# Six extra bf16 products of 512 columns ahead of each group in the two plain-sum passes of a graph network

### What does this kernel compute?

```python
# third layer (both ends and self loops), cut
edge_emb = ea @ W_edge + b_edge
agg = jax.ops.segment_sum(x[ei[1]] + edge_emb, ei[0], num_segments=n)
h1 = relu(batchnorm(agg @ W1 + b1));  return h1 @ W2 + b2
# fourth layer, cut
messages = (nodeFeatures @ W + b)[src] + (edgeFeatures @ We + be)
return jax.nn.relu(jax.ops.segment_sum(messages, dst, num_segments=n))
```

### What was edited?

Ahead of each group's products TensorE runs six bf16 products of 128 x 512 with the identity, three into each of the group's two banks. The group's own products start their accumulation afresh and overwrite what the readers of the banks use. The wait for the sums of four groups earlier now stands ahead of the six products; the waits for the marks and the gathers stand behind them.

```diff
         def tensor(e):
             for g in range(GROUPS):
+                if g >= 4:
+                    e.wait_ge(k.s_sum, GT * (p0 + g - 3))
+
+                for i in range(6):
+                    e.matmul(k.psum[g % 4 * 2 + i % 2], k.ident_b[:, :], k.none4[:, :, :].rearrange("p h n -> p (h n)"), start=True, stop=True)
                 e.wait_ge(k.s_mark, p0 + g + 1)
                 e.wait_ge(*st.gathered(g))
-                if g >= 4:
-                    e.wait_ge(k.s_sum, GT * (p0 + g - 3))
                 b = g % RING
                 for t in range(GT):
                     e.matmul(bank(g, t)[:, 0:F], hot[:, b, t, :], st.far[:, b, t, :], start=True, stop=True)
```

### Where does the old version spend its time?

The page is one execution under the profiler, slowest core; times in us unless marked ns, Lnnn a source line. Parts: engine busy times, 40 slices in busy tenths (PEclk is TensorE's granted clock), DMA queues, the critical chain, the costliest instruction groups (busy, mean ns, idle before and its releaser), DMA issues. The chain is left out here.

```text
span 16596.5 us, 205783 instructions
## 1 busy us (share of the span) xinstructions
PE 10317.4 (62%) x59883; PEld 8517.7 (51%) x60300; DVE 8714.0 (53%) x26923; ACT 2588.8 (16%) x6666; POOL 11015.8 (66%) x11472
## 2 busy tenths in 40 slices
PE   7733357777777776555555455554677777777777
PEld 2200036666666665334444444443566664666666
DVE  9900037777777778775555555555333332333331
ACT  0011123333333332121111111111000001100000
POOL 4777777777777772027777777775677771477773
PEclk9955568888878877675555555555555555555555
DMA  2021122222222222232222322223222222222222
GB/s 77 10 55 52 51 64 63 63 63 63 63 63 63 64 62 59 93 108 58 57 58 57 56 61 61 61 62 54 63 62 62 62 62 48 74 57 58 58 57 40
DMA packets 689254, 1005.85 MB, mean 61 GB/s; under 512 B 233758, under 2 KB 487660, under 8 KB 688172
## 3 DMA queue, kind: packets, MB, share of 16 engines
q0 software_dynamic: 392896, 680.65, 17.7%
q1 hardware_dynamic: 295276, 312.01, 6.2%
HBM read 812.97 MB, written 178.86 MB: 60 GB/s over the span
## 5 line engine op out<-in xcount | busy, mean ns | idle before, releaser
L633 POOL DMA_INDIRECT far_rel_dst<-table_xw,recs_rel_dst x1664 | 1588.3, 954 | 1408.5 <-DMA recs_rel_dst<-rec_dst 901.7
L1479 DVE TENSOR_TENSOR acc<-banks,acc 128x145 f32 (+1 forms) x3328 | 1011.3, 304 | 2714.3 <-PE banks L1463 2352.0
L633 POOL DMA_INDIRECT far_sum_dst<-table_h,recs_sum_dst x1664 | 1581.8, 951 | 1022.9 <-DMA recs_sum_dst<-rec_dst 516.1
L633 POOL DMA_INDIRECT far_sum_src<-table_h,recs_sum_src x1664 | 1576.3, 947 | 649.5 <-issue 429.7
L633 POOL DMA_INDIRECT far_att<-table_qv,recs_att x1664 | 1619.7, 973 | 569.0 <-issue 502.8
L532 POOL DMA_INDIRECT rec_dst<-stage_dst_sort,row_dst_sort x1563 | 1518.0, 971 | 678.3 <-issue 476.0
L633 POOL DMA_INDIRECT far_rel_src<-table_xw,recs_rel_src x1664 | 1585.3, 953 | 534.5 <-issue 506.8
L1355 DVE TENSOR_TENSOR acc<-banks,acc 128x128 f32 x3328 | 969.4, 291 | 1685.4 <-PE banks L1310 1321.8
L740 POOL DMA_INDIRECT rec_src<-moved_att,row_src x1563 | 1526.5, 977 | 476.5 <-issue 466.7
L1462 PE MATMUL banks<-far_sum_src,hot_sum_src 128*128 128x128 f32 x3328 | 1284.9, 490 | 744.8 <-issue 571.0
L1462 PE MATMUL banks<-far_sum_dst,hot_sum_dst 128*128 128x128 f32 x3328 | 1285.0, 490 | 644.4 <-issue 576.6
(11 more groups left out here) (287 smaller groups left out, 22356.3 us busy)
## 6 DMA issues: line engine op xcount, KB each, us to landing
table_xw<-xw_rel_tables SPq DMA_DIRECT2D x98, 512.0 KB, 2.6
far_att<-table_qv,recs_att POOLq DMA_INDIRECT x1664
far_rel_dst<-table_xw,recs_rel_dst POOLq DMA_INDIRECT x1664
far_rel_src<-table_xw,recs_rel_src POOLq DMA_INDIRECT x1664
far_sum_src<-table_h,recs_sum_src POOLq DMA_INDIRECT x1664
far_sum_dst<-table_h,recs_sum_dst POOLq DMA_INDIRECT x1664
rec_dst<-stage_dst_sort,row_dst_sort POOLq DMA_INDIRECT x1563
rec_src<-moved_att,row_src POOLq DMA_INDIRECT x1563
```

The costliest lines, as they stand in the source:

```text
L633: e.indirect_dma_start(out=self.far[:, g % RING, t, :], out_offset=None, in_=table, in_offset=bass.IndirectOffsetOnAxis(ap=index, axis=0)) ...
L1479: e.tensor_tensor(acc[:, bass.ds(at[t], 1), :], bank(g0, t).unsqueeze(1), acc[:, bass.ds(at[t], 1), :], ALU.add).then_inc(k.s_sum, 1)
```

### What were the times without the change?

| What | Value |
|---|---|
| median of three runs | 16636.81 us |
| the profiled execution, its own time | 16598.27 us |
| its span | 16596.5 us |
| granted TensorE clock over the span, share of full speed | 0.616 |
| TensorE matmuls busy | 10317.4 us (62%) |
| VectorE busy | 8714.0 us (53%) |
| GpSimd busy | 11015.8 us (66%) |
| gathers of the source pass, one of 1664, mean | 947 ns |
| gathers of the destination pass, one of 1664, mean | 951 ns |

### What did the forecast say?

The prediction took GpSimd's gathers, one every 1.25 us, to bound both sum passes, with the added TensorE products hidden behind them. Its terms on the path summed to 0 us, giving 16635 us, range 16590 to 16800 us.

### Faster or slower?

New time over old: 1.0036, so close to no change.

The changed kernel takes 16691.76 us (median of eight runs, 16680.32 to 16699.46) against 16630.92 us for the kernel before on the same chip: ratio 1.0036, 95% interval 1.0025 to 1.0047. It is slower by 0.36%, about 61 us (42 to 78 us by the interval). The profiled spans, one execution each, differ by 51.1 us (16647.6 less 16596.5); both were somewhat shorter than the medians.

The account below looks back on a forecast made before the run.

Parts of the forecast that it names:

- GpSimd sets the pace with a gather every 1.25 us: In both sum passes, a group of four gathers needs 5.0 us; 416 groups need 2080 of a pass's 2100 us.
- the clock would rise and the products fit: On TensorE in the sum passes, at the high clock a group costs about 3.1 us, within the gathers' 5.0 us.
- The dearest alternative: Float32 products hold TensorE's clock low: 1.05 us more a group, about 870 us, time 17510 us; chance of slower 0.26.
- GpSimd's 1.25 us does not depend on TensorE: In the sum passes, sooner products leave the gathers' pace unchanged, so the gain is nothing.
- the terms on the path sum to 0 us: Over both sum passes, the six added products a group neither lengthen nor shorten the time set by the gathers.
- the forecast of no change: For the whole kernel, 16635 us predicted, with chance 0.66 for the same time.
- The only way up that the prediction named: In the sum passes, TensorE's clock held low costs 6.1 us a group; a mixture would lie between; chance of slower 0.26.

### Why was the prediction wrong: the clock went as forecast, the pace of the gathers did not?

**The main cause.** The change is slower by 61 us because gathers on GpSimd, which set the pace of both sum passes, now more often start while VectorE builds a one-hot matrix (the "build", 0.68 us, once for each group of four gathers), and such a gather is held to the build's end. Held gathers rose from 61 to 252 of 3328, and the time that they lost from 18 to 72 us. That is 53 us of the trace, whose span grew by 51 us; the medians differ by 61 us with an interval of 42 to 78 us. With all the added work kept and the build tied to the landing of the gathers the ratio went back to 1.0000 (0.9991 to 1.0009); with the builds left out the added products changed the gathers' busy time by 0.2 us at most; and moving the build later in the kernel before by three added copies on VectorE, with TensorE's program untouched, cost 0.70%.

**That GpSimd sets the pace with a gather every 1.25 us: right.** In every kernel run a pass lasts as long as its gathers with their gaps of 0.30 us, and 15 to 19 us at its ends.

**That the clock would rise and the products fit: right.** The granted clock in the passes went from 0.50, its level of 1.2 GHz, to 0.80 to 0.82, a mixture of 1.2 and 2.4 GHz. The products of a group last 1.92 to 1.93 us from the first start to the last end where the clock is high all through, which is so in 400 of 832 groups (about 1.8 us busy was forecast for the high clock), and 3.55 to 3.57 us where it is low. The dearest alternative, a clock held low and about 870 us of loss, did not come.

**That GpSimd's 1.25 us does not depend on TensorE, and that the terms on the path sum to 0 us: this step failed.** GpSimd never waited longer for TensorE, but there is a chain from TensorE to GpSimd by way of VectorE. The build of a group starts when VectorE has added up the products of the group four earlier, and these sums start when the products end. Before, the products lasted 3.55 to 3.57 us in nearly every group, so the build started 0.7 to 1.0 us ahead of a gather's start in most groups and, 0.68 us long, was over just in time. With products of 1.9 to 3.6 us it starts anywhere from 6.2 to 8.5 us after the start of the earlier group's fourth gather, while undisturbed gathers start at 6.25, 7.50 and 8.75 us of that count. The term that was left out measured 53 us in the trace: 252 held gathers with 0.28 us each, less the 61 of before with 0.30 us each. Behind groups whose products ran wholly or in part at the high clock stand 68 of the 72 us.

**The range held the time, but by luck; the forecast of no change did not hold.** The only way up that the prediction named was a clock held low, in all or part of the groups; held gathers, which made 53 us of the loss in the trace, were in no term, and their loss happened to fit between 16590 and 16800 us. The clock and its ability to hide the added work were the question that was asked; what an earlier product would set off downstream was not.

**Why the loss is small.** A build over a gather's start costs at most 0.5 us, of 5.0 us a group, and 252 gathers in 832 groups were held. A held gather also delays all later ones, which moves them away from builds that are already placed. The kernel before with three copies added on VectorE shows it, where a build came near a start in nearly every group and the cost was 112 us: its builds start 8.58 us after the fourth gather's start at the median of the source pass, and an undisturbed gather would start at 7 x 1.25 = 8.75 us, 0.17 us later. With 0.68 - 0.17 - 0.13 = 0.38 us in each of 832 groups (0.13 us is the part of a build that costs nothing, see the last section) the loss would be 316 us. In the trace the next gather starts 0.39 us after the build at the median, and not 0.17 us, as earlier ones had been held.

Whether a clock that stayed high for whole passes would bring the collisions to an end or fix them in every group was not tried. Where the products of a group started on time and ran wholly at the high clock, the build starts 6.31 us (source pass) and 6.25 us (destination pass) after the fourth gather's start at the median, just beside the start of another gather at 6.25 us, so either could happen.

### What carries over to other kernels?

When GpSimd issues indirect gathers back to back and sets the pace, look in the timeline at where VectorE's operations with two SBUF inputs, as this build is, lie against the starts of the gathers: a small margin there is a hidden dependence, and any change of the engines upstream can spend it. A wait that ties such an operation to the landing of the gathers, and not to the end of TensorE's work, can keep it out of the way: here the kernel with such a wait ran at 1.0000 times the time of the kernel before, against 1.0036 without it. Here a higher clock of TensorE was worth nothing, as GpSimd set the pace.

### What did the runs show of the hardware?

**A gather is held by a VectorE build only at its start, and by a fixed rule.** In six traces (the kernels before and after, the wait for the landing, two added products, two and three copies), 1274 gathers were held: they started 0.034 us or more after a build, with R us of it left (R over 0.13 us). Each ended 0.81 to 0.83 us after the build's end; an undisturbed one takes 0.944 us. So the excess is R - 0.13 us, and below 0.13 us there is none. The largest is 0.5 us. Where the two start together it is the other way round: a gather that started within 0.033 us after the build (0.041 us in one case) took its usual time, and the build became longer, 0.72 to 0.76 us (54 cases in the changed kernel). No gather that started during VectorE's sums, which have one input in PSUM, was held: 446 of the changed kernel that had over 0.13 us of a sum left and no build beside them took at most 0.953 us.

The Trainium skill's "SBUF — State Buffer", section "SBUF: two separate sides", says that VectorE operations with two SBUF inputs and GpSimd operations that read SBUF contend for a shared pair of ports, by an exclusive lock that the first to start keeps for its whole instruction. The traces agree on the first half: the build, two SBUF inputs, holds a gather to its end, and the sums do not. They disagree on the other half: a build that starts 0.05 us or more into a running gather takes its 0.68 us undisturbed (the 541 builds of the changed kernel that started 0.05 to 0.90 us into a gather had a mean of 681 ns), so the gather does not keep the pair for its whole time. Only builds within the first 0.05 us of a gather were longer there, 698 ns on average.

**The granted clock with two and with six added products.** From 11800 to 13700 us, in the source pass, TensorE with two added products a group was busy 87% (1643.65 of 1900 us) at 0.50; with six it was busy 79% (1509.81 of 1900 us) at 0.82, where each product takes less time.

```profile
11800.00:13700.00 1900.00, 1509.81 (x8151) 1046.09 (x8277) 690.86 (x1880) 0.00 (x0) 1441.65 (x1505) 0.82 0.24 61
```
